# Building the first keys and queries of the second self attention inside the stage before it

## What was changed

The first batch's source, query and key are now projected in the convolutions' block (round J = 5), kept by ScalarE, and split by GpSimd (rounds 6 and 7); its first eight heads are stacked there, and the query turned there, while the key is turned by SyncE at the attention's opening. In the attention the query and key of the first batch are projected once more, from the kept source, at J = -7 and -6, for the second eight heads; GpSimd clears and splits for them, and SyncE stacks them ahead of the first maxima's row and turns them behind it. Padding of the values moves to VectorE's opening; the late batch's rescaling moves from VectorE's opening to J = -6, its transposes from J = -7 to -4. The first self attention (`hosted` false) is unchanged.

```diff
@@ -308,6 +308,65 @@
         sp.dma_start(k.pre_k[to:to + N, :, :], k.pre_k[0:N, :, :]).then_inc(k.pre["turned"], 16)
 
+OWN = ("src_proj", "src_sb", "q_proj", "k_proj", "q_sb", "k_sb", "cleared", "q_parts", "k_parts", "q_stacked", "k_stacked",
+       "turned")
+OWN_TURNED = 6 * 16
+OWN_KP = 3 * (H // 2) * SEQ // 2
+
+def own_keys(k):
+    return k.stream[:, 0:H // 2 * SEQ // 2].bitcast(BF16).rearrange("p (h t) -> p h t", h=H // 2)
+
+def own_project(k, pe, name, bank):
+    pe.matmul(k.ps[:, bank, :], w(k, name, "down"), k.xTs[:, 0, :], start=True, stop=True).then_inc(k.own["src_proj"], 1)
+    pe.wait_ge(k.own["src_sb"], 1)
+    pe.matmul(k.ps[:, bank + 1, :], w(k, name, "wq"), k.src[:, :], start=True, stop=True).then_inc(k.own["q_proj"], 1)
+    pe.matmul(k.ps[:, bank + 2, :], w(k, name, "wk"), k.src[:, :], start=True, stop=True).then_inc(k.own["k_proj"], 1)
+
+def own_keep(k, act, bank, qf, kf):
+    act.wait_ge(k.own["src_proj"], 1)
+    act.copy(k.src[:, :], k.ps[:, bank, :]).then_inc(k.own["src_sb"], 1)
+    act.wait_ge(k.own["q_proj"], 1)
+    act.copy(qf, k.ps[:, bank + 1, :]).then_inc(k.own["q_sb"], 1)
+    act.wait_ge(k.own["k_proj"], 1)
+    act.copy(kf, k.ps[:, bank + 2, :]).then_inc(k.own["k_sb"], 1)
+
+def own_clear(k, pool):
+    pool.memset(k.pre_q[64:P].rearrange("p h t -> p (h t)").bitcast(F32), 0.0).then_inc(k.own["cleared"], 1)
+    pool.memset(own_keys(k)[64:P].rearrange("p h t -> p (h t)").bitcast(F32), TWO_ONES).then_inc(k.own["cleared"], 1)
+    pool.wait_ge(k.own["cleared"], 2)
+
+def own_parts(k, pool, chain, which, full, parts):
+    pool.wait_ge(k.own[which + "_sb"], 1)
+    split_parts(pool, chain, full, parts, True, True, k.own[which + "_parts"])
+    pool.wait_ge(k.own[which + "_parts"], 1)
+
+def own_transfers(k, sp, qp, kp):
+    N, keys = PARTS * DH, own_keys(k)
+    sp.wait_ge(k.own["cleared"], 2)
+    sp.wait_ge(k.own["q_parts"], 1)
+    for n in range(PARTS):
+        sp.dma_start(k.pre_q[DH * n:DH * (n + 1), :, :], qp[0:64, n, :]).then_inc(k.own["q_stacked"], 16)
+    sp.wait_ge(k.own["q_stacked"], 16 * PARTS)
+    for to, at, rows_ in ((N, DH, 2 * DH), (N + 2 * DH, 0, DH), (2 * N, 2 * DH, DH), (2 * N + DH, 0, 2 * DH)):
+        sp.dma_start(k.pre_q[to:to + rows_, :, :], k.pre_q[at:at + rows_, :, :]).then_inc(k.own["turned"], 16)
+    sp.wait_ge(k.own["k_parts"], 1)
+    for n in range(PARTS):
+        sp.dma_start(keys[DH * n:DH * (n + 1), :, :], kp[0:64, n, :]).then_inc(k.own["k_stacked"], 16)
+
+def own_keys_turned(k, sp):
+    N, keys = PARTS * DH, own_keys(k)
+    sp.wait_ge(k.own["k_stacked"], 16 * PARTS)
+    for to in (N, 2 * N):
+        sp.dma_start(keys[to:to + N, :, :], keys[0:N, :, :]).then_inc(k.own["turned"], 16)
+
 def self_attention(k, name, scale, biased=True, load=None, arrived=None, following=None):
 
...
     SRC_AT, Q_AT, K_AT, V_AT, STACK_AT = -25, -21, -20, -1, -16
+    Q0_AT, K0_AT = -7, -6
     TURN_AT, Z_AT, ZT_AT, ZNT_AT, Y_AT, XT_AT = -3, 4, 6, 19, 20, 24
     FIRST, LAST = SRC_AT, (BATCH - 1) * PER_BATCH + XT_AT + 2
     TURNED, HALF_UNITS = 6 * 16, G * PER_BATCH // 2
-    AHEAD_AT, LATE_AT = 43, -7
+    AHEAD_AT = 43
     rotated = name == "L0a"
+    hosted = not rotated
+    LATE_AT = -4 if hosted else -7
     HALVES = 3
+    skip = 1 if hosted else 0
 
     def batch_at(J, at):
         b, r = divmod(J - at, PER_BATCH)
         return b if r == 0 and 0 <= b < BATCH else None
 
+    def made_at(J, at, late):
+        b = batch_at(J, at)
+        if hosted and not b:
+            return 0 if J == late else None
+        return b
+
...
+        q_half = lambda n: k.pre_q if hosted and n == 0 else qs[:, n % HALVES]
...
+        src_of = lambda b: k.src[:, :] if hosted and b == 0 else src[:, b % 2, :]
...
-                    if batch_at(J, SRC_AT) is not None:
+                    if made_at(J, SRC_AT, None) is not None:
                         project_src(batch_at(J, SRC_AT))
-                    if batch_at(J, Q_AT) is not None:
-                        project_q(batch_at(J, Q_AT))
-                    if batch_at(J, K_AT) is not None:
-                        project_k(batch_at(J, K_AT))
+                    if made_at(J, Q_AT, Q0_AT) is not None:
+                        project_q(made_at(J, Q_AT, Q0_AT))
+                    if made_at(J, K_AT, K0_AT) is not None:
+                        project_k(made_at(J, K_AT, K0_AT))
...
@@ -699,7 +783,18 @@
                         turn_src(batch_at(J, SRC_AT))
                     if batch_at(J, SRC_AT + 1) is not None and rotated:
                         add_src(batch_at(J, SRC_AT + 1))
-                    if batch_at(J, SRC_AT + 2) == 0:
+                    if J == Q0_AT + 1 and hosted:
+                        clear(1)
+                        pool.wait_ge(s["q_sb"], 1)
+                        split_parts(pool, chain, qf[:, :], qp, True, True, s["first_parts"])
+                        pool.wait_ge(s["first_parts"], 1)
+                        pool.wait_ge(s["k_sb"], 1)
+                        split_parts(pool, chain, kf[:, :], kp, True, True, s["first_parts"])
+                        pool.wait_ge(s["first_parts"], 2)
+                        clear(2)
+                        clear_q(0)
+                        pool.wait_ge(s["q_cleared"], 3)
+                    if batch_at(J, SRC_AT + 2) == 0 and not hosted:
                         clear(0)
...
             @block.vector
             def _(dve):
                 chain = Chain(dve, s["chain"])
-                late_rescale(k, dve)
 
                 def maxima(J, a):
                     hh, i = J + LEAD, 4 * (J + LEAD) + a
@@ -800,10 +894,14 @@
                     stats(b)
 
                 for J in range(FIRST, LAST):
-                    if batch_at(J, Q_AT + 1) == 0:
+                    if J == FIRST and hosted:
+                        pad_v()
+                    if J == LATE_AT - 2 and hosted:
+                        late_rescale(k, dve)
+                    if batch_at(J, Q_AT + 1) == 0 and not hosted:
                         dve.wait_ge(s["q_sb"], 1)
                         split_parts(dve, chain, qf[:, :], qp, True, True, s["first_parts"])
-                    if batch_at(J, K_AT + 1) == 0:
+                    if batch_at(J, K_AT + 1) == 0 and not hosted:
                         dve.wait_ge(s["k_sb"], 1)
                         split_parts(dve, chain, kf[:, :], kp, True, True, s["first_parts"])
                         pad_v()
...
                 for J in range(FIRST, LAST):
                     if 0 <= J < PIECES and load:
                         load(sp, J)
+                    if hosted and J == FIRST:
+                        own_keys_turned(k, sp)
+                    if hosted and J == TURN_AT + 1:
+                        stack_q(1)
+                        stack_k(1)
                     if group_at(J, TURN_AT + 1) is not None:
                         put_maxima(group_at(J, TURN_AT + 1))
                     if J == AHEAD_AT + 8:
                         ahead_stack(k, sp, following)
                     if J == AHEAD_AT + 11:
                         ahead_turn(k, sp, following)
-                    if half_at(J, STACK_AT) is not None:
+                    if hosted and J == TURN_AT + 2:
+                        turn_q(1)
+                        turn_k(1)
...
     W = lambda n, r=P: w(k, name, n, r)
     bc = lambda n, c=D: W(n).unsqueeze(1).to_broadcast([P, NT, c])
     OFFSETS = 6
+    AHEAD_AT, following = 5, "L3a"
...
+        qf = sb("qf", [P, SEQ])
+        kf = sb("kf", [P, SEQ])
+        qp = k.pre_qp
+        kp = k.stream[:, OWN_KP:OWN_KP + PARTS * SEQ // 2].bitcast(BF16).rearrange("p (c t) -> p c t", c=PARTS)
...
+            @block.sync
+            def _(sp):
+                own_transfers(k, sp, qp, kp)
...
+                    if J == AHEAD_AT:
+                        pe.wait_ge(s["ye_in"], 2 * NT * BATCH)
+                        pe.wait_ge(s["xT_sb"], 1)
+                        own_project(k, pe, following, E_BANK)
...
+                    if J == AHEAD_AT:
+                        own_keep(k, act, E_BANK, qf[:, :], kf[:, :])
...
+                own_clear(k, pool)
...
                 for J in range(BATCH + OFFSETS - 1):
+                    if J == AHEAD_AT + 1:
+                        own_parts(k, pool, chain, "q", qf[:, :], qp)
+                    if J == AHEAD_AT + 2:
+                        own_parts(k, pool, chain, "k", kf[:, :], kp)
```

More of the change, by code:

```diff
@@ L383, in project_src @@
                         pe.wait_ge(k.xT_in[b], 16)
-                    take(WORK, "src_sin" if rotated else "src_ready", b + 1)
+                    take(WORK, "src_sin" if rotated else "src_ready", b + 1 - skip)
                     pe.matmul(ps[:, WORK, :], w(k, name, "rot" if rotated else "down"), k.xTs[:, b, :], start=True,
@@ L388, in project_q @@
                 def project_q(b):
-                    pe.wait_ge(s["src_ready"], b + 1)
+                    if b or not hosted:
```

(66 more changed lines are left out.)

## The program it belongs to

```python
# third layer's last part, per batch (b, L=512, d=128)
xc = silu(pointwise(causal_depthwise_conv(x) + bias)); x1 = x + xc
combined = top-2-weighted sum over 8 experts of silu(x1 @ expert)
h = rmsnorm(x1 + combined @ out_w.T);  x = layernorm(x + h + ff(h))

def _L3_attn_ref(x, W_down, tokeys, toqueries, tovalues, W_unify, b_unify):
    scale = s ** (-0.25)                       # s = 8, h = 16
    xd = (x @ W_down).reshape(b, t, h, s)
    keys = jnp.einsum('bthk,hik->bthi', xd, tokeys) * scale
    queries = jnp.einsum('bthk,hik->bthi', xd, toqueries) * scale
    values = jnp.einsum('bthk,hik->bthi', xd, tovalues)
    attn = jax.nn.softmax(jnp.einsum('bqhs,bkhs->bhqk', queries, keys), axis=-1)
    out = jnp.einsum('bhqk,bkhs->bqhs', attn, values).reshape(b, t, e)
    return out @ W_unify + b_unify
```

## Baseline

| | |
|---|---|
| median of three runs | 3053.64 us |
| the profiled execution's own time | 3053.59 us |
| its span | 3051.9 us |
| TensorE, VectorE, ScalarE, GpSimd busy | 86%, 67%, 44%, 33% |
| second self attention opens | 2344.2 us |
| GpSimd's four instructions of one split, 128x512 | 0.61 + 1.15 + 0.61 + 1.18 us |
| first scores / first turned scores / last turned scores | 2366.5 / 2386.1 / 2596.0 us |

### Profiler output for the unedited kernel

The page is one execution under the profiler, slowest core; times in us unless marked ns, Lnnn a source line. Parts: engine busy times, 40 slices in busy tenths (PEclk is TensorE's granted clock), DMA queues, the critical chain, the costliest instruction groups (busy, mean ns, idle before and its releaser), DMA issues. The chain is left out here.

```text
span 3051.9 us, 43590 instructions
## 1 busy us (share of the span) xinstructions
PE 2638.9 (86%) x15420; PEld 1239.9 (41%) x15420; DVE 2046.5 (67%) x5377; ACT 1332.0 (44%) x2294; POOL 1000.7 (33%) x1252
## 2 busy tenths in 40 slices
PE   6998879978876989899988999988864999899998
PEld 1333334423323433445563444444432333345555
DVE  6896851179997755676784666656677887764444
ACT  2775642275542642221213433435641577463221
POOL 3212100078896102333443554563145211210000
PEclk9998989988887999999999999998975999899999
DMA  5322400000003401022230000003100221420000
GB/s 124 71 35 41 82 22 1 1 0 0 1 0 66 108 3 29 19 53 57 53 75 19 1 1 1 1 1 63 23 0 16 52 46 28 92 52 1 4 4 7
DMA packets 52132, 95.63 MB, mean 31 GB/s; under 512 B 14966, under 2 KB 36266, under 8 KB 46462
## 3 DMA queue, kind: packets, MB, share of 16 engines
q1 hardware_dynamic: 50620, 90.39, 14.1%
q10 hardware_dynamic: 1296, 2.47, 0.3%
HBM read 46.20 MB, written 1.38 MB: 16 GB/s over the span
## 5 line engine op out<-in xcount | busy, mean ns | idle before, releaser
L2074 POOL TENSOR_TENSOR mamba_dbu<-mamba_du,mamba_b 128x512 f32<-128x512 f32 x128 | 244.1, 1907 | 42.8 <-DVE mamba_du L2130 12.5
L2109 DVE TENSOR_TENSOR_SCAN stream<-mamba_da,mamba_dbu 128x512 f32<-128x512 f32 x128 | 215.1, 1681 | 18.3 <-issue 13.1
L1809 PE MATMUL ps<-stream,weights 128*128 128x512 f32 x256 | 154.3, 714 | 57.7 <-DVE stream L2119 42.6
L2979 DVE CUSTOM_DVE_ANT_0 ps<-ps,bconst 128x512 f32<-128x512 f32 (+3 forms) x256 | 119.3, 511 | 117.1 <-PE ps L2800 117.1
L726 DVE TENSOR_REDUCE L3a_negmax<-ps 128x1 f32<-128x512 f32 x256 | 160.6, 682 | 25.0 <-PE ps L414 24.9
L726 DVE TENSOR_REDUCE L0a_negmax<-ps 128x1 f32<-128x512 f32 x256 | 160.6, 681 | 24.1 <-PE ps L414 24.0
L3044 ACT ACTIVATE skv_probs<-ps 128x1024 f32<-128x1024 f32 (+3 forms) x128 | 90.2, 704 | 178.4 <-PE ps L2825 178.4
L537 ACT ACTIVATE L0a_probs<-ps 128x512 f32<-128x512 f32 x256 | 141.7, 600 | 60.1 <-PE ps L433 59.2
L537 ACT ACTIVATE L3a_probs<-ps 128x512 f32<-128x512 f32 x256 | 142.0, 600 | 56.5 <-PE ps L433 55.5
L166 POOL TENSOR_SCALAR vareps<-mv 128x4 f32<-128x4 f32 x19 | 7.7, 403 | 418.2 <-DVE mv L1522 418.0
L191 PE MATMUL ps<-stream,xT 128*64 128x512 f32 x512 | 130.1, 626 | 14.8 <-DVE moa_v L2574 6.6
(11 more groups left out here) (674 smaller groups left out, 6547.4 us busy)
## 6 DMA issues: line engine op xcount, KB each, us to landing
moa_masks<-picked SPq DMA_DIRECT2D x32, 512.0 KB, 6.7
stream<-stream SPq DMA_DIRECT2D x28, 192.0 KB
stream<-gate_up_down_in SPq DMA_DIRECT2D x16, 272.0 KB, 3.5
stream<-value_output_in SPq DMA_DIRECT2D x16, 256.0 KB, 3.6
pre<-gates SPq DMA_DIRECT2D x32, 128.0 KB
stream<-ffn_in SPq DMA_DIRECT2D x16, 180.5 KB, 3.1
pre<-pre SPq DMA_DIRECT2D x40, 64.0 KB
L0a_qs<-L0a_qs SPq DMA_DIRECT2D x16, 128.0 KB
```

The lines of the kernel that those rows point to most:

```text
L1809: pe.matmul(ps[:, SUM_BANK + j, :], k.ident, hc[:, (J * i + j) % RING, :], start=n == 0, stop=n == N - 1).then_inc(s["summed"], 1)
L2074: pool.tensor_tensor(dbu[:, m % RING, :], du[:, b % 2, j, :], bsb[:, i % B_RING, :], ALU.mult).then_inc(s["dbu_ready"], 1)
L2109: dve.tensor_tensor_scan(out=hs[:, m % RING, :], data0=da[:, m % RING, :], data1=dbu[:, m % RING, :], initial=0.0, op0=ALU.mult, op1=ALU.a ...
L2979: last = dve.tensor_tensor_reduce(ps[:, bank + a, 0:n], ps[:, bank + a, 0:n], later[:, SEQ - n:], -1.0, 3e38, ALU.add, ALU.min, negmax[:, ...
```

## Measured

Change in run time: -0.29%.

The changed kernel takes 3043.84 us against 3054.42 (medians of 19 runs each), a ratio of 0.9971 with a 95% interval from 0.9964 to 0.9979: faster, by about 9 us by the ratio (the two medians differ by 10.6). The profiled executions differ by 8.4 us (spans of 3051.9 and 3043.5).

What follows compares the result with a forecast made beforehand. A chain of latencies was taken to set the time where the change acts: -15.2 + 3.9 + 0.5 + 0.8 = -10.0 us, giving 3043.6 us, with 3038 to 3050 holding it 8 times in 10.

Steps and rivals of the forecast that it cites:

- The main term: Attention's opening: with only the keys' turn left there, first scores start from 2351.3, 15.2 us earlier.
- the keys' turn: Attention's opening: the keys' second transfer, issued about 2345.2, takes 6 us from issue to first scores.
- TensorE's and ScalarE's idle gap in the convolutions: Before 2319.2: idle 9.3 us (TensorE) and 12.6 (ScalarE), holding three projections of 2.05 us with ScalarE's copies between.
- GpSimd's split of the query: Convolutions: 3.6 us of query parts push the seventh round's square and root by 2.4, 1 us reaching the stage's end.
- the split of the keys: Convolutions: GpSimd's key parts fit before the last residual.
- the rescaling of the late batch: Between the attention's first and second rounds of maxima, on DVE, which sets the pace: gives back 3.86 us.
- two projections: In the attention, the two moved projections cost about 0.5 us.
- the second half: Second eight heads: their turn, issued after the first maxima's row, lands about 0.8 us after it is needed.
- the gain would reach the end whole: All of the -10.0 us falls before the TensorE-bound stretch, so it should reach the kernel's end undiminished.
- The strongest way to the other side: GpSimd and SyncE's queue delay maxima's row and second half 15 us more, convolutions' shift 5: 3064 us; slower given 0.06.

## Afterwards

### Why the prediction was right, and which of its terms were not

The time was forecast at 3043.6 us, 10.0 less than before, with faster by over 0.3% as the likeliest outcome. It was 3043.84 against 3054.42, a ratio of 0.9971 (0.9964 to 0.9979). So the size fits, but the gain is 0.29% by the ratio, and whether it is over or under 0.3% isn't decided by this interval. The main term was right; several others were not, and that the total came so close is in part luck.

- Main cause, forecast: the attention opened with a chain (projections, splits, stacking and copying, called stack and turn) ahead of its first scores, and most of it would leave that chain. It did: from the opening to the first scores 22.2 us before, 4.8 after. With the keys' split and stack alone put back to the opening, the first scores came at 14.8 us and the kernel took 3049.8 us, 6.7 more than the changed kernel's 3043.09 beside it. The first scores came 15.2 us earlier in the forecast, and 17.4 - 1.6 = 15.8 in the traces. Two errors hide in that: the keys' turn was given 6.0 us from its issue to the scores and took 4.7 (2347.34 to 2352.04), and the convolutions grew by 1.57 us instead of 1.
- TensorE's and ScalarE's idle gap in the convolutions would hold the projections: it did. GpSimd's split of the query would push the square behind it and so lengthen the convolutions by 1 us, and the split of the keys would fit in at no cost. The keys' split, put at nothing, cost 0.8 us of the 1.57, which leaves 0.8 for the query's, about as forecast: without it the stretch took 25.81 us instead of 26.62 (25.05 before the change). Beside it VectorE's rescaling of the last batch takes 3.87 us instead of 3.06, which is those 0.8 us.
- Failed step, from the first scores to the first turned scores: the rescaling of the late batch (the last one of the stage before) would stand on VectorE's path for 3.86 us, as long as its row of before, and two projections for 0.5. This stretch grew by 1.1 us only. The row of 3.86 us had been taken beside GpSimd's memsets; in the new place GpSimd stands idle, and it takes 1.11. With two memsets put beside it again it took 3.45. The projections cost nothing there: VectorE took 10.9 us for the first sixteen maxima with the rescaling between them, against 9.9 without it before, and did not wait for TensorE.
- Failed step, the second half (heads nine to sixteen): its keys would land 0.8 us after they are needed. TensorE waited 2.54 and 2.58 us in two profiles of the same program, and in the first of them its granted clock then stood at 0.50 for 5.6 us, with which the stretch took 2.6 us more. With the copying of the queries issued ahead of the transfer that brings the maxima (the maxima's row), the wait was gone, and the stretch from the first turned scores to the first copy of weighed values took 15.5 us, against 14.6 before the change and 17.3 to 19.9 with it.
- The last two errors nearly cancel: 4.4 forecast and 1.1 measured for the first of these stretches, 0.8 forecast and 2.7 to 5.3 measured for the second. That the gain would reach the end whole held: from the last of these marks to the end 651.1 us before, 650.7 after.
- The strongest way to the other side, GpSimd's and SyncE's queues holding back the maxima's row and the second half by 15 us, and the convolutions by 5, did not happen: the first maxima's row was issued 16.7 us after the first scores, against 14.7 before.

### What to carry to other kernels

A stage's opening that is a chain of latencies can be made in idle gaps of the stage before, and most of what leaves it is kept, not all: here 17.4 us left it, and by the marks of two profiles 9.4 and 12.0 were kept. When a step moves to another place, take its duration from a row with the neighbours that it will have, not from its old row: the same four instructions took 3.86 us beside GpSimd's memsets and 1.11 beside an idle GpSimd. Behind the moved steps look for the next transfer in the same in-order queue: here it was that of the second eight heads' keys, for which TensorE had not waited before and now waited 2.5 us.

### What the runs showed of the hardware

VectorE's rescaling of 128x512 took 1.11 us with GpSimd idle, 3.45 and 3.86 beside its memsets, and 3.06 to 3.98 beside its arithmetic, depending on which. For the last batch of the convolutions it went from 3.06 to 3.87 when a split of the keys came beside it, 0.8 us on the way to the stage's end.

TensorE's granted clock fell to 0.50 behind a wait of 2.54 us in one execution, and stayed at 1.00 behind one of 2.58 us in another of the same program. In two slightly changed kernels it fell behind a wait of 2.33 us and stayed behind one of 2.28. The Trainium skill's page "TensorE: Matmul & The Clock Gate", section "HAM oscillation — how this bites in real kernels", tells of a kernel whose waits for transfers, longer than these, each put the matmuls behind them on the throttled clock; with the waits here two executions agree and two do not. Eleven idle matmuls put into the wait left the clock at 1.00 behind it, but so did the second execution of the changed kernel with nothing in it. One profile with a filled wait is therefore no proof that filling it helped.
